# Layer norms moved into the value projection, a first key projection in halves, and other buffers for the feed-forward network

## The diff under test

The lists of steps are reordered. In the prologue the contexts (`H2`, `H3`) and the first `Wk` come ahead of `x`; the first layer norm becomes steps `l` and `a` of the list; the first key projection `K` is done in halves, `C` for the contexts and `J` for x; `Q1.2` and `S8` come ahead of `o6`, and `o0` follows `o11`. In the pairs `L` moves ahead of `V2` and `A` ahead of `P0`; in the last pair `N0` and `N1` move into the value projection and `W0` two units ahead. The load of the next pair's contexts is issued one block later than that of its x. The warm-up is 10 transposes for 24. The FFN's buffers are laid out in another order, so that `wgu0` no longer lies over `wqT`.

```diff
 PRO_STEPS = """
-    k0 H0 H1 H2 H3 k1 K0 k2 K1 q0 K2 q1 Q0.0 q2 Q0.1 v0 Q0.2 v1 v2 q3 q4 q5 z Q1.0
-    q6 q7 y Q1.1 Z q8 q9 q10 q11 o6 o7 o8 o9 o10 o11 Q1.2 S8 E8 R8 o0 o1 o2 S9 o3 o4 o5 E9""".split()
+    k0 H2 H3 l k1 C0 a H0 H1 k2 C1 C2 J0 q0 J1 q1 J2 q2 Q0.0 v0 Q0.1 v1 Q0.2 v2 q3 q4 q5 z Q1.0
+    q6 q7 y Q1.1 Z q8 q9 q10 q11 Q1.2 S8 o6 E8 R8 o7 o8 o9 o10 o11 o0 o1 o2 S9 o3 o4 o5 E9""".split()
 PAIR_STEPS = """
-    V0 V1 R1 V2 V3 L
-    P0 Q2.0 S2 D0 O0 A E2 R2 Q2.1
+    V0 V1 R1 L V2 V3 A
+    P0 Q2.0 S2 D0 O0 E2 R2 Q2.1
...
 LAST_STEPS = """
-    V0 V1 R1 V2 V3
-    P0 Q2.0 S2 D0 O0 E2 R2 Q2.1 N0
-    P1 Q2.2 S3 D1 O1 E3 Y0 R3 N1 T0
+    V0 V1 R1 V2 N0 V3 N1
+    P0 Q2.0 S2 D0 O0 E2 R2 Q2.1
+    P1 Q2.2 S3 D1 O1 E3 Y0 R3 W0 T0
     P2 Q3.0 Q3.1 Q3.2 S4 D2 O2 E4 Y1 R4 T1
-    P3 X0 X1 S5 O3 E5 Y2 R5 X2 X3 W0
+    P3 X0 X1 S5 O3 E5 Y2 R5 X2 X3
     P4 S6 g0 O4 E6 Y3 R6 W1
-    P5 S7 u0 O5 E7 Y4 R7 N2
+    P5 S7 u0 O5 E7 R7 Y4 N2
...
-WARM_UP = 24
+WARM_UP = 10
...
         x2T = [sbuf(ffn, "x2T0", [P, 2, DC, 4 * TOK], F32R)]
-        wgu_tiles = gu_tiles(0, 4)
-        wgu10 = sbuf(ffn, "wgu10", [P, 2, 2, DC, P], F32R)
-        res_b = sbuf(ffn, "res_b", [P, 2, D])
         hidden = sbuf(ffn, "hidden", [P, 2, 2, 512], F32R)
         silu = sbuf(ffn, "silu", [P, 2, 512])
         st_d = sbuf(ffn, "st_d", [P, 2, D])
-        wgu_tiles += gu_tiles(4, 5)
+        wgu1_2 = gu_tiles(1, 3)
+        wgu10 = gu_tiles(10, 11)
+        res_b = sbuf(ffn, "res_b", [P, 2, D])
+        wgu_tiles = gu_tiles(0, 1) + wgu1_2
         res_a = sbuf(ffn, "res_a", [P, 2, D])
+        wgu_tiles += gu_tiles(3, 5)
...
+            load_wk(0)
+            sp.dma_start(xin[:, 2:4, :], in_rows(ctx, 0)).then_inc(ctx_in, 16)
             for m in range(2):
                 sp.dma_start(xin[:, m], x[m]).then_inc(x_first[m], 16)
-            load_wk(0)
-            sp.dma_start(xin[:, 2:4, :], in_rows(ctx, 0)).then_inc(ctx_in, 16)
...
-            sp.wait_ge(ring_full, pro.done("H3"))
-            load_next(0)
+            sp.wait_ge(ring_full, pro.done("H1"))
+            load_next_x(0)
+            load_next_ctx(0)
...
                     if i + 2 < PAIRS and g == FIRST_BLOCK[i] + 5:
                         sp.wait_ge(ring_full, ring.done("H3"))
-                        load_next(i + 1)
+                        load_next_x(i + 1)
+                    if i + 2 < PAIRS and g == FIRST_BLOCK[i] + 6:
+                        load_next_ctx(i + 1)
...
-            layer_norm(0)
-            layer_norm_apply(0)
...
-                    elif step == "L":
+                    elif step in ("L", "l"):
                         layer_norm(i + 1)
-                    elif step == "A":
+                    elif step in ("A", "a"):
                         layer_norm_apply(i + 1)
...
+                    elif job[0] in "CJ":
+                        cols = slice(int(job[1]) * P, (int(job[1]) + 1) * P)
+                        blocks = slice(2, 4) if job[0] == "C" else slice(0, 2)
+                        op = product(bank[:, 0:2 * TOK], lambda a, c: wkT[:, a, c, cols], lambda b, c: hT[:, b, c, blocks])
```

More of the change, by code:

```diff
@@ L101, in ring_jobs @@
 def ring_jobs(steps):
-    return [s for s in steps if s[0] in "VQHKOYXkvqogu"]
+    return [s for s in steps if s[0] in "VQHKCJOYXkvqogu"]
 def split_jobs(steps):
@@ L262, in build @@
         wd = sbuf(ffn, "wd", [P, NT, 2, D], F32R)
-        wgu_tiles += gu_tiles(7, 10) + [wgu10]
+        wgu_tiles += gu_tiles(7, 10) + wgu10
         res = [res_a[:, 0], res_a[:, 1], res_b[:, 0], res_b[:, 1]]
@@ L378, in store_wo, with load_next_x, load_next_ctx @@
                 sp.dma_start(wo_scratch[kv], woT[kv % 2][:].bitcast(F32)).then_inc(done, 16)
-            def load_next(i):
+            def load_next_x(i):
                 sp.dma_start(xin[:, 0:2, :], in_rows(x, i + 1)).then_inc(x_in, 16)
+            def load_next_ctx(i):
                 sp.dma_start(xin[:, 2:4, :], in_rows(ctx, i + 1)).then_inc(ctx_in, 16)
-            sp.wait_ge(ring_full, pro.done("H3"))
-            load_next(0)
+            sp.wait_ge(ring_full, pro.done("H1"))
+            load_next_x(0)
+            load_next_ctx(0)
             sp.wait_ge(z_chain, 2)
@@ L615, in evacuate @@
                     done, bank = ring.done(job), ring.bank(job)
-                    if job[0] == "K":
+                    if job[0] in "CJ":
+                        j, t = int(job[1]), int(job[0] == "C")
+                        high(done, bank, [kT[0:HD, HIGH, j].rearrange("p (b t s) -> p b t s", b=2, t=2)[:, :, t],
+                                          k3T[TAIL * j:TAIL * (j + 1), HIGH].rearrange("p (b t s) -> p b t s", b=2, t=2)[:, :, t]],
+                             2 * TOK, shape=(("p (b s) -> p b s",), {"b": 2}))
+                    elif job[0] == "K":
                         j = int(job[1])
@@ L859, in evacuate, with dst @@
                     done, bank = ring.high(job), ring.bank(job)
-                    if job[0] == "K":
+                    if job[0] in "CJ":
+                        j, t = int(job[1]), int(job[0] == "C")
+                        def dst(part):
+                            return [kT[0:HD, part, j].rearrange("p (b t s) -> p b t s", b=2, t=2)[:, :, t],
+                                    k3T[TAIL * j:TAIL * (j + 1), part].rearrange("p (b t s) -> p b t s", b=2, t=2)[:, :, t]]
+                        low(done, bank, dst(LOW), dst(HIGH), 2 * TOK, shape=(("p (b s) -> p b s",), {"b": 2}))
+                    elif job[0] == "K":
                         j = int(job[1])
@@ L1056, in project @@
                     needs = ["H0", "H1", "H2", "H3"] if job[0] == "K" or job[:2] in ("Q0", "Q1") else []
-                    if steps is PRO_STEPS and job[0] == "K":
+                    if job[0] in "CJ":
+                        needs = ["H2", "H3"] if job[0] == "C" else ["H0", "H1"]
                         needs.append(f"k{job[1]}")
@@ L1108, in scores @@
                     if u == UNITS:
-                        pe.wait_ge(ring_free, ring.done("K2"))
+                        pe.wait_ge(ring_free, ring.done("J2" if i < 0 else "K2"))
                     elif u == 2:
```

## The program it belongs to

```python
# 16 heads, 4 key/value heads, head width 96
def xattn(latents, context, Wq, Wk, Wv, Wo):
    hidden = jnp.concatenate([context, latents], axis=1)      # keys and values: context and x
    q = latents @ Wq.T; k = hidden @ Wk.T; v = hidden @ Wv.T
    attn = softmax(q k^T / sqrt(96))                          # per head, 128 x 256
    return (attn @ v) @ Wo.T

x = x + tanh(g_xattn) * xattn(layernorm(x), ctx, Wq, Wk, Wv, Wo)
# W[k, n] = scales[g_idx[k], n] * (w4[k, n] - (z4[g_idx[k], n] + 1)), for gate, up (512 x 1376), down (1376 x 512)
x = x + tanh(g_ffn) * ((silu(layernorm(x) @ Wg) * (layernorm(x) @ Wu)) @ Wd)
```

## Where the time went without the edit

| | before |
|---|---|
| median of 3 runs | 571.01 us |
| profiled execution, its own time | 570.25 us |
| span of that execution | 568.4 us |
| TensorE busy, share of the span | 540.1 us, 95% |
| VectorE busy | 357.6 us, 63% |
| ScalarE busy | 265.6 us, 47% |
| mean granted TensorE clock | 0.993 |
| prologue, 0 to 55.14 us: TensorE busy | 45.25 us |
| pair 0, 55.14 to 140.01 us: TensorE busy | 82.42 of 84.87 us |
| pair 1, 140.01 to 229.41 us: TensorE busy | 83.78 of 89.40 us |
| pair 2, 229.41 to 313.25 us: TensorE busy | 82.10 of 83.84 us |
| last pair, 313.25 to 407.00 us: TensorE busy | 88.44 of 93.75 us |

### Its profile

How to read it: one execution, slowest core, us unless ns; L and a number is a source line. 1 busy time by engine, 2 the same in 40 slices (tenths; PEclk the granted TensorE clock), 3 DMA queues, 4 the chain that set the end, 5 groups by cost and what they waited for, 6 DMA issues and landing times.

```text
span 568.4 us, 8408 instructions
## 1 busy us (share of the span) xinstructions
PE 540.1 (95%) x3097; PEld 467.9 (82%) x3097; DVE 357.6 (63%) x701; ACT 265.6 (47%) x712; POOL 137.3 (24%) x199
## 2 busy tenths in 40 slices
PE   7979999999999799999999989899999999999997
PEld 6868988879988688988888978777888878888885
DVE  4687599796699677599966589658644324211112
ACT  3556467744567454476664365657233321111110
POOL 1001365352266332345531243230000000000000
PEclk9999999999999899999999989999999999999999
DMA  8978947865747774656735783331643101200001
GB/s 219 260 279 339 333 165 246 306 232 207 235 168 243 261 247 145 218 188 223 247 106 184 242 284 119 92 135 38 210 118 98 48 15 74 75 0 1 0 1 74
DMA packets 38550, 94.87 MB, mean 167 GB/s; under 512 B 4392, under 2 KB 14650, under 8 KB 36078
## 3 DMA queue, kind: packets, MB, share of 16 engines
q1 hardware_dynamic: 32494, 53.83, 29.2%
q10 hardware_dynamic: 2160, 23.59, 11.8%
q0 software_dynamic: 3856, 16.91, 8.7%
HBM read 75.32 MB, written 19.07 MB: 166 GB/s over the span
## 4 chain that ended last, share of the span: by engine, by line
PE 64%; DVE 21%; DMA 8%; ACT 4%; issue 2%; POOL 1%; SPq 0%; DVEq 0%; ACTq 0%; POOLq 0%
PE ps_ring L1049 16%; PE ps_ring L1020 11%; PE ps_scores L1020 10%; PE ps_ring L1155 6%; PE ps_pt L1193 5%; PE ps_ring L1193 5%; PE ps_ring L1142 5%; DMA wgu_scratch<-dq_q 4%; PE ps_scores L1122 4%; DMA dq_q<-_L_ffn_gate_qweight_dram 3%; DVE pT L939 3%; DVE oT L903 2%; DVE negmax L889 2%; DVE dq_q L811 2%; DVE q3T L748 1%
## 5 line engine op out<-in xcount | busy, mean ns | idle before, releaser
L518 POOL TENSOR_SCALAR probs<-probs,rsums 128x256 f32<-128x256 f32 x128 | 61.6, 495 | 114.0 <-DVE rsums L894 114.0
L1049 PE MATMUL ps_ring<-hT,wqT 128*128 128x256 f32 x576 | 76.8, 286 | 1.7 <-DVE wqT L747 1.7
L1049 PEld LDWEIGHTS ps_ring<-hT,wqT 128*128 128x128 f32 x576 | 72.1, 191 | 3.3 <-DVE wqT L747 2.1
L1155 PE MATMUL ps_ring<-woT,oT 128*128 128x512 f32 x288 | 73.3, 400 | 0.0
L1020 PE MATMUL ps_ring<-x2T,wgu 128*128 128x512 f32 (+1 forms) x288 | 67.9, 390 | 1.3 <-DVE wgu L840 1.3
L539 POOL TENSOR_TENSOR dq_q<-dq_q,dq_t 128x688 f32<-128x688 f32 (+2 forms) x27 | 40.8, 1512 | 102.5 <-DVE dq_q L811 102.5
L1155 PEld LDWEIGHTS ps_ring<-woT,oT 128*128 128x128 f32 x288 | 54.9, 193 | 12.4 <-issue 0.2
L1142 PE MATMUL ps_ring<-pT,v_sb 128*96 128x512 f32 x192 | 51.8, 405 | 13.4 <-DVE pT L939 13.4
L1020 PEld LDWEIGHTS ps_ring<-x2T,wgu 128*128 128x128 f32 (+1 forms) x288 | 53.1, 186 | 13.1 <-issue 1.5
L648 ACT ACTIVATE probs<-ps_scores,negmax 128x256 f32<-128x256 f32 x128 | 58.4, 468 | 8.2 <-DVE negmax L889 8.2
L1020 PE MATMUL ps_scores<-x2T,wgu 128*128 128x512 f32 (+1 forms) x240 | 56.4, 390 | 0.0
(11 more groups left out here) (117 smaller groups left out, 917.1 us busy)
## 6 DMA issues: line engine op xcount, KB each, us to landing
woT<-wo_scratch ACTq DMA_DIRECT2D x15, 1536.0 KB, 7.2
wo_scratch<-woT SPq DMA_DIRECT2D x4, 1536.0 KB, 6.7
wgu_scratch<-dq_q SPq DMA_DIRECT2D x16, 344.0 KB, 3.1
st_gu<-wgu_scratch SPq DMA_DIRECT2D x20, 256.0 KB, 4.5
wo_raw<-in_L_xattn_Wo_dram SPq DMA_DIRECT2D x1, 3072.0 KB, 15.9
dq_q<-_L_ffn_gate_qweight_dram SPq DMA_DIRECT2D x8, 344.0 KB, 4.3
dq_q<-in_L_ffn_up_qweight_dram SPq DMA_DIRECT2D x8, 344.0 KB, 3.9
dq_q<-_L_ffn_down_qweight_dram SPq DMA_DIRECT2D x10, 256.0 KB, 3.4
```

What stands on the lines that cost most here:

```text
L518: op = nc.gpsimd.tensor_scalar(probs[:, u % 2, h], probs[:, u % 2, h], rsums[:, u % 2, h:h + 1], 1.0, ALU.mult, ALU.mult)
L1049: op = nc.tensor.matmul(dst, stationary(a, c), moving(b, c), start=(c == 0 and n == 0), stop=(c == DC - 1 and n == len(PASSES) - 1))
L1155: op = nc.tensor.matmul(bank, oT[:, u % 2, pa, j], woT[u // 2 % 2][:, pb, j], start=(j == 0 and n == 0), stop=(j == QT - 1 and n == len(PA ...
```

## Measured

Run time went up by 1.2%.

| | before | changed |
|---|---|---|
| median of 20 runs | 567.24 us (564.66 to 573.52) | 573.98 us (570.57 to 578.62) |
| ratio to before, 95% interval | | 1.0116 [1.0087, 1.0146] |
| profiled execution, its time and span | 570.25, 568.4 us | 573.14, 571.3 us |
| TensorE busy | 540.1 us | 543.6 us |

The account below looks back on a forecast made before the run. TensorE was taken to bound the kernel, busy 540.1 of 568.4 us, so only waits could be won: -3 - 2.2 + 3 - 3.1 + 3 = about -2 us, giving 569 us, range 561 to 576.

Parts of the forecast that it names:

- contexts first: Prologue: putting the contexts first should take back about 1 us of the first key projection.
- The Wo transposes: Prologue: o0 directly after o11 must wait for its buffer's store, landing 6.7 us after issue; 3 us counted lost.
- earlier scores: Prologue: scores S8 ahead of the Wo transposes save the wait for the exponentials, 1.2 us.
- Pairs 0 to 2: Next norm's statistics leave the stretch before VectorE's split of the probabilities; about 1 us a pair, 3 us in all.
- The 3.4 us wait of pair 1: Pair 1: this wait hangs on the weights' DMA chain and stays.
- Last pair: Last pair: removed waits and an earlier W0 give 3.1 us, a new wait for N0's rows costs 3 us.
- the early norm: Last pair: N0's rows land near 324.2 us, holding VectorE back some 4 us; TensorE can hide perhaps 1.
- the removed waits: Last pair: the 2.10 us wait behind the first late norm goes, and an earlier W0 gives about 1 us.
- the slower case: Whole kernel: 577 us if both new waits reach TensorE whole, 6 and 5 us, and its clock falls behind each.

## Review

### Why the prediction was wrong

The kernel became slower by 1.2% (567.24 to 573.98 us, ratio 1.0116 [1.0087, 1.0146]), and 569 us, about 2 us below the 571.01 us known then, had been forecast. The cause is the prologue. With its old start and its old order of Wo transposes both put back, and all else as changed, the kernel took 566.67 us (ratio 0.9975 [0.9938, 1.0011]), beside 566.73 of the kernel before. It is two separate costs: with the start alone put back it took 571.03 us, with the Wo order alone 570.67 us. The larger of the two is the place of one step, the apply of the first layer norm: one step sooner in the list, all else as changed, the kernel took 568.81 us. For these two parts the forecast had 1 us won and 1.8 us lost.

- **The start: the step that failed.** The forecast said that contexts first would take back about 1 us of the first key projection, and it had no term for the shorter warm-up. It followed TensorE's first product, which did begin sooner (9.65 for 11.40 us), and not VectorE's queue, on which the layer norm of x now stood behind the splits of the contexts, and its apply behind the evacuation of the first key half, which had to be computed first. x was transposed at 15.30 us for 7.45, and the first query projection began at 27.48 us for 21.04. Putting the old start back took back 2.95 us, and 4.00 us where the old Wo order was back too (570.67 to 566.67). Moving the apply ahead of that half in the list, a change of one step, took back 5.17 us with either Wo order (573.98 to 568.81 and 570.67 to 565.50): x was transposed at 13.44 us and the queries began at 23.80. Of these 3.68 us, 1.86 come from the shorter wait of TensorE, 0.80 us for 2.76, and 1.82 from its rate, as the transposes of x took 1.06 us for 1.94. With 24 warm-up transposes alone the queries began as soon, at 23.94 us, but the time, 574.68 us, ratio 1.0079 [1.0039, 1.0119], leaves open what that is worth. Whether contexts first, with the apply in its right place, wins the forecast 1 us is open too: 565.50 us is not told apart from the 566.67 us of the old start.
- **The Wo transposes: right mechanism, term too small.** The forecast had the evacuation that refills the weight buffer wait for the buffer's store, and counted 3 us of loss against 1.2 us won by earlier scores, 1.8 net. The order cost 3.31 us net (573.98 less 570.67), the same with the apply moved sooner (568.81 less 565.50), and 4.36 us with the old start (571.03 less 566.67). ScalarE waited 4.44 us for the first buffer and 2.34 us for the second, whose wait had not been counted; how the 3.31 us divide between the two is not shown.
- **Pairs 0 to 2: right direction in the traces.** About 1 us a pair was forecast, from taking the statistics of the next norm out of the stretch ahead of the split of the probabilities. TensorE's waits for that split between 55 and 313 us fell from 9.6 us before to 3.6 us with the old prologue put back. In that run pairs 0 and 2 were 0.55 and 0.77 us shorter than before. The 3.4 us wait of pair 1, of which the forecast said that it stays, was not there in the changed kernel (pair 1: 84.47 us for 89.40). The profiled execution of before took 570.25 us, 3 us above that kernel's median of 567.24, and with the changed lists for the pairs pair 1 took 83.24 to 86.04 us in six traces, so that wait may have been that execution's own; with one trace of before this stays open.
- **Last pair: right mechanism, a little too kind.** A wait of VectorE of some 4 us for the rows of the early norm, and of TensorE of about 3, was forecast to use up what the removed waits give. VectorE waited 3.16 us and TensorE 3.10 us, and the stage grew by 0.78 us (by 2.06 us with the old prologue put back).
- **The base, and the range.** Three runs of before gave 571.01 us, twenty gave 567.24. The forecast's 569 us was a gain over the first and would be a loss over the second. The range, 561 to 576, held the time, but not for its reasons: the slower case that it named, 577 us, had waits of 6 and 5 us reach TensorE for the store and for the late norm, and the longest were 1.81 and 3.10 us. To a loss of over 1% it gave 0.13, against 0.27 for a gain.

### What to carry to other kernels

When a list of steps drives several engines, follow each moved step on every engine that takes part in it: a product that starts sooner is no gain if the next engine must evacuate it before it does what the rest of the work waits for. Before a step that overwrites a buffer is moved up, take the time since the store of that buffer was issued, for each buffer, and count what filled it. A start or a wait read from one profiled execution should be held against the median of several runs before it is put into a sum.

### What the runs showed of the hardware

At the start of the changed kernel TensorE ran at little more than half its later rate, while the record of its clock shows full speed. By stretches (us; busy us of TensorE, its weight loads, VectorE, ScalarE, GpSimd; granted clock, DMA share, GB/s):

```profile
5.00:10.00 5.00, 3.26 (x14) 2.67 (x15) 2.58 (x4) 1.73 (x4) 0.00 (x0) 1.00 1.01 291
10.00:15.00 5.00, 2.54 (x12) 2.25 (x11) 3.30 (x10) 1.21 (x3) 0.71 (x1) 1.00 1.05 267
...
44.00:46.00 2.00, 1.08 (x5) 1.08 (x6) 2.00 (x5) 0.00 (x0) 0.00 (x0) 0.62 0.19 35
46.00:48.00 2.00, 2.00 (x11) 2.00 (x11) 0.66 (x2) 0.11 (x1) 0.00 (x0) 0.53 0.58 169
```

The first key half, 12 matmuls begun at 9.65 us, took 2.90 us. With 24 warm-up transposes for 10 it took 1.66 us, and 12 matmuls of the same shape took 2.93 us at 44.92 us of this trace, where the recorded clock had fallen to 0.62 and 0.53. The Trainium skill, "TensorE: Matmul & The Clock Gate", in the caveats of "Seeing it yourself", says that on trn2 the recorded clock events have been seen to be unreliable. This trace agrees (1.00 recorded beside 2.90 us), and here the matmuls' own duration is the better witness.

The same wait had two outcomes. After 2.23 us of idle time ahead of the Wo transposes the kernel before kept its clock:

```profile
42.00:44.00 2.00, 2.00 (x21) 2.00 (x19) 1.79 (x4) 1.51 (x4) 0.00 (x0) 1.00 0.77 239
```

With the whole prologue put back, so with the same list of work up to there, it fell after 2.24 us to the lower level, 1.2 GHz:

```profile
40.43 0.33 PE L1115 MATMUL ps_ring<-ident,wo_raw 128*128 128x128 f32 x1 [2.24 <-DVE wqT L759]
...
40.00:42.00 2.00, 1.57 (x12) 1.56 (x13) 2.00 (x4) 0.44 (x1) 0.00 (x0) 0.85 0.18 32
42.00:44.00 2.00, 2.00 (x11) 1.98 (x10) 0.97 (x3) 0.76 (x2) 0.00 (x0) 0.50 0.81 253
44.00:46.00 2.00, 2.00 (x17) 1.98 (x16) 1.27 (x2) 1.18 (x2) 0.00 (x0) 0.79 0.39 107
```

The value projection began at 56.61 us there and at 54.89 before, though the query projections before it agree within 0.1 us. The fall shows in the changed kernel too (its product at 44.92 us took 2.93 for 1.68 us), and with the start alone or the Wo order alone put back (0.50 from 42 to 44 and from 46 to 48 us); with the apply moved sooner the clock stayed at 1.00 there, with either Wo order. Whether one kernel has it in every execution was not tried, so 1 to 2 us of any single trace of this prologue may be such a fall.
